# Decoder layer: output projection ahead of the attention product, and the block writes of the queries issued by ScalarE

## The chip, the cores and the metric

One core of one Trainium2 chip runs the whole program. The metric is the device time of one execution in microseconds; the number that counts is the median of three runs.

## The reference

A post-norm decoder layer in float32 on x of shape (8, 128, 512), that is 8 sequences of 128 tokens with 512 channels:

```python
x = layernorm(x + self_attention(x))            # its attention runs over the 8 sequences
x = layernorm(x + cross_attention(x, ctx))      # the part that the change touches
x = layernorm(x + mixture_of_3_experts(x))      # tanh, gelu, silu; two chosen per sequence

def cross_attention(x, ctx):                    # 32 query heads of 128, 8 key/value heads
    q = rmsnorm((x @ q_w.T) by head, q_norm_w)
    k = rmsnorm((ctx @ k_w.T) by head, k_norm_w); v = (ctx @ v_w.T) by head
    p = softmax(q @ k.T / sqrt(128) + mask)     # each key head serves 4 query heads
    return (p @ v, heads side by side) @ o_w.T
```

## The kernel before

The program is written engine by engine: each engine has one hand-written list of operations, in order, and semaphores say what an operation waits for. An engine stands still at a wait, with all that is listed behind it.

First come self-attention, keys and values (to about 145 us in the profile). The middle is cross-attention in 64 steps (`NT`), one for each pair of key head `g` and sequence `b`; step t handles 4 query heads of 128 tokens. At the end come the feed-forward experts in 6 units (from about 645 us), overlapped at the seam with the last steps. Products are made of float32 values split in a high and a low part, three matmuls for one, so nearly each tile needs a copy (high part, ScalarE or POOL) and a subtraction (low part, VectorE or POOL) before TensorE reads it.

What one step t passes through:
- TensorE `queries(t)`: 12 matmuls of 512 columns (L1366 to L1368) into one of two banks. VectorE `block_q(t)` transposes the bank in 32x32 blocks into `q_b` (L1019), the SP queue writes `q_b` to DRAM in four DMAs, `q_out(t)` (L406), and reads it back turned, `q_in(t)`, into `q_t` (L414). ScalarE `square_q(t)` takes the sums of squares from the bank (L768), VectorE `mean_q` (L1013) and POOL (L518) make `q_rstd` of them.
- TensorE `scores(t)` (L1378). VectorE `scores(t)` scales and masks into `sx` (L1031) and takes the row maximum (L1036). ScalarE `exps(t)` (L775), VectorE `row_recip` (L1040), ScalarE `normalise(t)` (L783). VectorE `block_probs(t)` blocks `sx` into `p_b` (L1046). There is one `sx` and one `p_b`: the next scores wait until `p_b` is written.
- SP `p_out(t)` writes `p_b` to DRAM (L421), `p_in(t)` reads it back turned in four DMAs into `pt` (L430), once the write has landed. ScalarE `save_p(t)` makes `pt_hi`, VectorE `p_rest(t)` makes `pt_lo` (L874).
- TensorE `attend(t)`: 3 matmuls (L1228). ScalarE `save_attention(t)` makes `at_hi`, VectorE `attention_rest(t)` makes `at_lo`. TensorE `project_out(t)`: 12 matmuls (L1400 to L1402). VectorE `add_o(t)` adds them to `x` (L1056).

Each engine's loop runs over i and handles several t at once. TensorE's loop is scores(i), attend(i - 2), queries(i + 3), project_out(i - 2). VectorE's is mean_q(i + 1), scores(i), attention_rest(i - 2), row_recip(i), block_q(i + 3), block_probs(i), p_rest(i - 1), add_o(i - 2). ScalarE's is save_attention(i - 2), exps(i), normalise(i), save_p(i - 1), square_q(i + 3). SP's is p_out(i), q_out(i + 3), p_in(i), q_in(i + 3), then now and then a load of weights (`load_wq`, `load_wo`); all DMAs of the kernel are SP's. POOL splits these weights (`split_wq`, `split_wo`) and the values (`split_v`) and makes the `q_rstd`.

In the last steps the layer norm of the sequences that are done (`stats_when_added`, `ln_apply`, `ln_rsqrt` on POOL), their transposes for the feed-forward part (`turn_x2`, `save_x2`, `x2_rest`) and the first expert's first products (`before_activation`, `activate`) are put between.

Of the kernel before, what the change touches and what calls it, by code (L numbers as in the profile page):

```python
# [164 lines left out]
def build(nc, x_nat, x_cols, x_rows, ctx_t, mask, wq_t, wkv_t, wo_t, qn_w, kn_w,  # L165
          gate_wt, gate_last, gate_bias, w1, b1_t, w2, b2, out, q_dram, p_dram):
    with ExitStack() as stack:
# [170 lines left out]
        def _(sp):  # L338
# [60 lines left out]
            def q_out(t):  # L399

                n = t % 2
                sp.wait_ge(s.q_blocked, t + 1)
                after(sp, s.q_in_dma[n], 16 * (t // 2))
                blocks = q_dram[n].rearrange("h (j c) (i r) -> i c (h j) r", j=NB, i=NB)
                for i in range(NB):
                    sp.dma_start(blocks[i], q_b[NR * i:NR * i + NR, n, :].rearrange("p (n r) -> p n r", r=NR)  # L406
                                 ).then_inc(s.q_out_dma[n], 16)

# [36 lines left out]
            q_out(0)  # L445
            q_in(0)
            load_wo(2)
            q_out(1)
            q_in(1)
            load_wo(3)  # L450
            q_out(2)
            q_in(2)
            for i in range(NT):
                g, j = i // B, i % B
                p_out(i)
                if i + 3 < NT:
                    q_out(i + 3)
# [7 lines left out]
                if j == 2 and g < G - 1:  # L465
                    load_wo(4 * g + 4)
                if j == 3 and g < G - 1:
                    load_wo(4 * g + 5)
# [29 lines left out]
        def _(pool):  # L498
# [125 lines left out]
            for i in range(NT):  # L624
# [8 lines left out]
                if j == 1:  # L633
                    split_v(g, 1)
                    if g:
                        split_wo(4 * g + 2)
                        split_wo(4 * g + 3)
# [10 lines left out]
                if last and j >= 2:  # L648
# [4 lines left out]
                    ln_rsqrt(3 + j - 2, j - 2)  # L653

            split_ff(6, 7)
            ln_rsqrt(9, 6)
            split_ff(7, 8)
            ln_rsqrt(10, 7)
            split_ff(8, 12)
# [9 lines left out]
        def _(act):  # L669
# [90 lines left out]
            def square_q(t):  # L760

                act.wait_ge(s.q_blocked, t + 1)
                after(act, s.q_mean, t - 1)
# [48 lines left out]
            for i in range(NT):  # L812
                if i >= 2:
                    save_attention(i - 2)
                exps(i)
# [5 lines left out]
                if i >= NT - 4:  # L821
                    if i == NT - 4:
                        act.wait_ge(s.v_lo_done, 2 * G)
                    save_x2(i - NT + 4)
                    row_sum(i - NT + 4)
            save_x2(4)
            row_sum(4)
            save_p(LAST - 1)

# [14 lines left out]
            save_attention(LAST - 1)  # L844
            save_p(LAST)
            activate(0, 1)
            save_x2(5)
            row_sum(5)
            save_attention(LAST)
# [20 lines left out]
        def _(dve):  # L870
# [200 lines left out]
            for i in range(NT):  # L1071
                b = i - NT + 6
                if i + 1 < NT:
                    mean_q(i + 1)
                scores(i)
                if i >= 2:
                    attention_rest(i - 2)
# [447 lines left out]
```

## Time and profile before

| | |
|---|---|
| median of 3 runs | 797.06 us (792.24 to 797.47) |
| the profiled execution | 793.63 us, of which the span from first to last instruction is 791.9 us |
| TensorE matmul busy | 733.2 us (93%) |
| VectorE busy | 536.1 us (68%) |
| ScalarE busy | 435.0 us (55%) |
| POOL busy | 365.4 us (46%) |
| mean granted clock of TensorE | 0.972 |
| DMA packets' time | 50.5% of 16 engines' span |

A row of a timeline gives the start in us from the span's start, the length, the engine, the line, the operation and the tiles it writes and reads; a time in brackets is how long the engine had been idle just before, with the engine that released it. SPq is the queue of SP: the length of a DMA's row there is the time that the issue holds the queue, not the transfer. Issuing DMAs does not count as busy.

### The profile page before, as it was taken

What the parts mean: (1) busy time and instruction counts of PE and PEld (TensorE: products, weight loads), DVE (VectorE), ACT (ScalarE), POOL (GpSimd) and SP (SyncE); (2) the same over time, 40 slices, a digit from 0 to 9 for tenths busy, and PEclk for the clock granted to TensorE, in tenths of its full rate; (3) what the DMA queues carried; (4) which work ended last, traced back from release to release, by engine and by line L of the source; (5) the groups of instructions that cost most, each with busy time, mean ns of one, the idle gap of its engine ahead of it and who ended that gap; (6) DMA issues with size and microseconds to landing.
All of it is one profiled execution on the core that took longest, in us unless ns stands there. A gap on an engine that the chain in (4) does not pass through costs nothing.

```text
span 791.9 us, 12194 instructions
## 1 busy us (share of the span) xinstructions
PE 733.2 (93%) x3494; PEld 608.1 (77%) x3494; DVE 536.1 (68%) x1142; ACT 435.0 (55%) x1691; POOL 365.4 (46%) x331
## 2 busy tenths in 40 slices
PE   6999999699999999999999999999986897699996
PEld 5788788488788888888788788888775675478885
DVE  6776521567677777776776776777677699983636
ACT  4455233466667676677676677677665533222221
POOL 5453522626546546635635635644416379800101
PEclk9999999899999999999999999999997999799999
DMA  8542101667667767777667676776662422200101
GB/s 288 182 159 80 31 12 43 150 161 184 185 159 189 191 179 174 187 191 181 171 181 182 170 184 175 174 191 166 154 178 75 160 67 80 80 1 1 53 1 53
DMA packets 238498, 107.33 MB, mean 136 GB/s; under 512 B 144352, under 2 KB 212064, under 8 KB 238432
## 3 DMA queue, kind: packets, MB, share of 16 engines
q1 hardware_dynamic: 238432, 106.56, 50.5%
q8 instruction: 28, 0.46, 0.3%
q14 instruction: 38, 0.31, 0.1%
HBM read 70.85 MB, written 35.65 MB: 134 GB/s over the span
## 4 chain that ended last, share of the span: by engine, by line
DVE 31%; PE 29%; ACT 17%; DMA 8%; issue 7%; SPq 6%; POOL 1%; DVEq 0%; POOLq 0%; ACTq 0%
ACT sx L775 9%; PE bank L1228 7%; DVE sx L1031 6%; ACT sx L783 6%; PE bank L1438 5%; DVE neg_max L1036 4%; DMA pt<-p_dram 4%; DVE p_b L1046 4%; DVE x L1056 4%; PE bank L1238 3%; SPq L430 3%; PE bank L1240 3%; PE bank L1239 3%; DMA p_dram<-p_b 3%; DVE junk_b L1125 2%
## 5 line engine op out<-in xcount | busy, mean ns | idle before, releaser
L518 POOL TENSOR_TENSOR q_rstd<-q_ms,neghalf 128x4 f32<-128x4 f32 x64 | 64.6, 1009 | 205.2 <-DVE q_ms L1013 205.0
L775 ACT ACTIVATE sx<-sx,neg_max 128x128 f32<-128x128 f32 x256 | 99.8, 391 | 63.0 <-DVE neg_max L1036 63.0
L783 ACT ACTIVATE sx<-sx,rsum 128x128 f32<-128x128 f32 x256 | 82.0, 391 | 15.7 <-DVE rsum L1040 15.7
L1046 DVE STREAM_TRANSPOSE p_b<-sx 128x512 f32<-128x512 f32 x64 | 45.5, 712 | 47.8 <-ACT sx L783 47.8
L1378 PEld LDWEIGHTS bank<-k_t,q_t 128*128 128x128 f32 x512 | 68.0, 194 | 10.5 <-DMA q_t<-q_dram 5.5
L1031 DVE SCALAR_TENSOR_TENSOR sx<-bank,q_rstd,mask_sb 128x128 f32<-128x128 f32 x256 | 71.7, 341 | 3.7 <-POOL q_rstd L518 3.4
L1378 PE MATMUL bank<-k_t,q_t 128*128 128x128 f32 x512 | 68.7, 278 | 4.7 <-DVE sx L1031 3.9
L518 POOL TENSOR_TENSOR rstd<-ve,neghalf 128x1 f32<-128x1 f32 (+1 forms) x18 | 11.8, 654 | 132.6 <-DVE ve L982 127.0
L671 ACT ACTIVATE at_hi<-bank 128x512 fp32r<-128x512 f32 x64 | 38.4, 599 | 61.8 <-PE bank L1228 61.8
L1366 PE MATMUL bank<-wq_hi_a,x_hi 128*128 128x512 f32 x176 | 69.5, 395 | 0.0
L768 ACT ACTIVATE junk<-bank 128x128 f32<-128x128 f32 x256 | 65.9, 267 | 6.5 <-DVE q_b L1019 6.5
L1400 PE MATMUL bank<-wo_hi_a,at_hi 128*128 128x512 f32 x176 | 69.2, 393 | 0.0
L1401 PE MATMUL bank<-wo_lo_a,at_hi 128*128 128x512 f32 x176 | 69.2, 393 | 0.0
L1402 PE MATMUL bank<-wo_hi_a,at_lo 128*128 128x512 f32 x176 | 69.1, 393 | 0.0
L1367 PE MATMUL bank<-wq_lo_a,x_hi 128*128 128x512 f32 x176 | 69.1, 392 | 0.0
L1368 PE MATMUL bank<-wq_hi_a,x_lo 128*128 128x512 f32 x176 | 69.0, 392 | 0.0
L837 ACT ACTIVATE hid<-bank,b_sb 128x512 f32<-128x512 f32 x24 | 16.6, 690 | 83.1 <-PE bank L1228 64.4
L1040 DVE RECIPROCAL rsum<-esum 128x4 f32<-128x4 f32 x64 | 11.4, 178 | 70.4 <-ACT sx L775 70.4
L874 DVE TENSOR_TENSOR pt_lo<-pt,pt_hi 128x512 fp32r<-128x512 f32 x64 | 49.3, 771 | 11.5 <-ACT pt_hi L671 11.1
L1019 DVE STREAM_TRANSPOSE q_b<-bank 128x512 f32<-128x512 f32 x64 | 45.0, 703 | 15.9 <-PE bank L1368 15.9
L768 ACT ACTIVATION_READ_ACCUMULATOR junk<-bank 128x1 f32 x256 | 51.4, 201 | 0.0
L1438 PE MATMUL bank<-w_hi,hid_hi 128*128 128x512 f32 x96 | 40.8, 425 | 11.2 <-DVE hid_lo L874 11.1
(178 smaller groups left out, 2056.0 us busy)
## 6 DMA issues: line engine op xcount, KB each, us to landing
q_dram<-q_b SPq DMA_DIRECT2D x256, 64.0 KB, 2.3
q_t<-q_dram SPq DMA_DIRECT2D x64, 256.0 KB, 2.9
p_dram<-p_b SPq DMA_DIRECT2D x64, 256.0 KB, 2.3
pt<-p_dram SPq DMA_DIRECT2D x256, 64.0 KB, 2.0
raw<-wq_t SPq DMA_DIRECT2D x32, 256.0 KB, 3.1
raw<-wo_t SPq DMA_DIRECT2D x32, 256.0 KB, 3.1
raw<-w SPq DMA_DIRECT2D x24, 256.0 KB, 2.7
cols<-x_cols SPq DMA_DIRECT2D x8, 256.0 KB, 3.1
```

The source lines that it names most:

```text
L518: return pool.tensor_tensor(dst, src, neghalf[:, 0:n], ALU.pow)
L768: ins = act.activation(junk[:, bass.ts(h, P)], pb[Q_BANKS[t % 2]][:, bass.ts(h, P)], ACT.Square, accum_out=q_ss[:, t % 2, h:h + 1])
L775: ins = act.activation(sx[:, h, :], sx[:, h, :], ACT.Exp, bias=neg_max[:, h:h + 1], accum_out=esum[:, h:h + 1])
L783: ins = act.activation(sx[:, h, :], sx[:, h, :], ACT.Copy, scale=rsum[:, h:h + 1])
L1031: ins = dve.scalar_tensor_tensor(out=sx[:, h, :], in0=pb[0][:, bass.ts(h, P)], scalar=q_rstd[:, t % 2, h:h + 1], in1=mask_sb[:], op0=ALU.m ...
L1046: dve.transpose(out=p_b[:].rearrange("p (j h r) -> p h j r", j=NB, h=R), in_=sx[:].rearrange("p h (j c) -> p h j c", j=NB)).then_inc(s.p_b ...
L1366: pe.matmul(bank_, x_hi[:, k, tok], hi, start=(k == 0), stop=False)
L1367: pe.matmul(bank_, x_hi[:, k, tok], lo, start=False, stop=False)
L1378: ins = pe.matmul(pb[0][:, bass.ts(h, P)], q_t[:, t % 2, h, :], k_t[:, g, bass.ts(b, P)], start=True, stop=True)
L1400: pe.matmul(pb[4][:], at_hi[:, h, :], hi, start=(h == 0), stop=False)
L1401: pe.matmul(pb[4][:], at_hi[:, h, :], lo, start=False, stop=False)
L1438: ins = pe.matmul(pb[Y_BANKS[t]][:], w[:, m, bass.ts(t, P)], r[e][:, m, :], start=(m == 0 and i == 0), stop=(finish and i == 2))
```

## The change

Three things are changed together.
- TensorE's loop becomes scores(i), project_out(i - 3), attend(i - 2), queries(i + 3): the output projection stands one step later and ahead of the attention product. The lists of the other engines follow: VectorE's loop is now mean_q(i + 1), scores(i), add_o(i - 3), row_recip(i), attention_rest(i - 2), block_probs(i), block_q(i + 3), p_rest(i - 1); ScalarE's is exps(i), save_attention(i - 2), normalise(i), save_p(i - 1), square_q(i + 3).
- `q_out` is gone from SP. The same four DMAs stand at the head of ScalarE's `square_q(t)`, behind its wait for `q_blocked` and a wait for the reading of two steps ago, and ahead of the squares.
- Loads and splits of `wo` and `v`, the layer norms and the seam to the feed-forward part move by one step; one more projection, product and transpose stands behind the loop.

```diff
@@ -396,16 +396,6 @@
                 after(sp, s.wo_lo_done, m - 1)
                 sp.dma_start(raw[:, 2 + m % 2, :], wo_t[m]).then_inc(s.wo_dma[m % 2], 16)
 
-            def q_out(t):
-
-                n = t % 2
-                sp.wait_ge(s.q_blocked, t + 1)
-                after(sp, s.q_in_dma[n], 16 * (t // 2))
-                blocks = q_dram[n].rearrange("h (j c) (i r) -> i c (h j) r", j=NB, i=NB)
-                for i in range(NB):
-                    sp.dma_start(blocks[i], q_b[NR * i:NR * i + NR, n, :].rearrange("p (n r) -> p n r", r=NR)
-                                 ).then_inc(s.q_out_dma[n], 16)
-
             def q_in(t):
 
                 n = t % 2
@@ -442,19 +432,14 @@
             load_wo(1)
             for m in range(2, 6):
                 load_wq(m)
-            q_out(0)
             q_in(0)
             load_wo(2)
-            q_out(1)
             q_in(1)
             load_wo(3)
-            q_out(2)
             q_in(2)
             for i in range(NT):
                 g, j = i // B, i % B
                 p_out(i)
-                if i + 3 < NT:
-                    q_out(i + 3)
                 p_in(i)
                 if i + 3 < NT:
                     q_in(i + 3)
@@ -462,9 +447,9 @@
                     load_wq(4 * g + 6)
                 if j == 1 and g < G - 1:
                     load_wq(4 * g + 7)
-                if j == 2 and g < G - 1:
+                if j == 3 and g < G - 1:
                     load_wo(4 * g + 4)
-                if j == 3 and g < G - 1:
+                if j == 4 and g < G - 1:
                     load_wo(4 * g + 5)
                 if j == 4 and g < G - 2:
                     load_wq(4 * g + 8)
@@ -630,11 +615,11 @@
                     pool.wait_ge(s.v_saved, 2 * B)
                 if j == 0 and not last:
                     split_wq(4 * g + 5)
-                if j == 1:
+                if j == 2 and g:
+                    split_wo(4 * g + 2)
+                    split_wo(4 * g + 3)
+                if j == 3:
                     split_v(g, 1)
-                    if g:
-                        split_wo(4 * g + 2)
-                        split_wo(4 * g + 3)
                 if j == 4 and not last:
                     split_wq(4 * g + 6)
                     split_wq(4 * g + 7)
@@ -645,18 +630,20 @@
                     split_wo(4 * g + 5)
                 if j == 7 and g < G - 2:
                     split_wq(4 * g + 8)
-                if last and j >= 2:
+                if last and j >= 3:
                     if j == 5:
                         pool.wait_ge(s.q_done, NT)
                     if j >= 5:
                         split_ff(2 * (j - 5), 2 * (j - 5) + 2)
-                    ln_rsqrt(3 + j - 2, j - 2)
+                    ln_rsqrt(3 + j - 3, j - 3)
 
             split_ff(6, 7)
+            ln_rsqrt(8, 5)
+            split_ff(7, 8)
             ln_rsqrt(9, 6)
-            split_ff(7, 8)
+            split_ff(8, 9)
             ln_rsqrt(10, 7)
-            split_ff(8, 12)
+            split_ff(9, 12)
             pool.wait_ge(s.s_done, NT)
             split_ff(12, 20)
             pool.wait_ge(s.o_done, NT)
@@ -760,6 +747,12 @@
             def square_q(t):
 
                 act.wait_ge(s.q_blocked, t + 1)
+                n = t % 2
+                after(act, s.q_in_dma[n], 16 * (t // 2))
+                blocks = q_dram[n].rearrange("h (j c) (i r) -> i c (h j) r", j=NB, i=NB)
+                for i in range(NB):
+                    act.dma_start(blocks[i], q_b[NR * i:NR * i + NR, n, :].rearrange("p (n r) -> p n r", r=NR)
+                                  ).then_inc(s.q_out_dma[n], 16)
                 after(act, s.q_mean, t - 1)
                 after(act, s.q_squared, t)
                 if t == 0:
@@ -810,22 +803,23 @@
             square_q(2)
 
             for i in range(NT):
+                exps(i)
                 if i >= 2:
                     save_attention(i - 2)
-                exps(i)
                 normalise(i)
                 if 1 <= i < LAST:
                     save_p(i - 1)
                 if i + 3 < NT:
                     square_q(i + 3)
-                if i >= NT - 4:
-                    if i == NT - 4:
+                if i >= NT - 3:
+                    if i == NT - 3:
                         act.wait_ge(s.v_lo_done, 2 * G)
-                    save_x2(i - NT + 4)
-                    row_sum(i - NT + 4)
...
@@ -1069,49 +1064,53 @@
                 ln_stats(b)
 
             for i in range(NT):
-                b = i - NT + 6
+                b = i - NT + 5
                 if i + 1 < NT:
                     mean_q(i + 1)
                 scores(i)
+                if i >= 3:
+                    add_o(i - 3)
+                row_recip(i)
+                if b >= 1:
+                    ln_apply(2 + b, b - 1)
                 if i >= 2:
                     attention_rest(i - 2)
-                if b >= 1:
-                    ln_apply(2 + b, b - 1)
-                row_recip(i)
+                block_probs(i)
                 if i + 3 < NT:
                     block_q(i + 3)
-                block_probs(i)
                 if 1 <= i < LAST:
                     p_rest(i - 1)
-                if i >= NT - 4:
-                    x2_rest(i - NT + 4)
-                if i >= 2:
-                    add_o(i - 2)
                 if b >= 0:
                     stats_when_added(b)
+                if i >= NT - 3:
+                    x2_rest(i - NT + 3)
 
 
             def hid_rest(unit, m):
...
@@ -1413,14 +1412,14 @@
 
             for i in range(NT):
                 scores(i)
+                if i >= 3:
+                    project_out(i - 3)
                 if i >= 2:
                     attend(i - 2)
                 if i + 3 < NT:
                     queries(i + 3)
-                if i >= NT - 4:
-                    turn_x2(i - NT + 4)
-                if i >= 2:
-                    project_out(i - 2)
+                if i >= NT - 3:
+                    turn_x2(i - NT + 3)
 
 
             def before_activation(unit, m):
@@ -1441,15 +1440,17 @@
                     ins.then_inc(s.y_done, 1)
 
 
+            project_out(LAST - 2)
+            turn_x2(3)
+            attend(LAST - 1)
+            before_activation(0, 0)
+            project_out(LAST - 1)
             turn_x2(4)
-            before_activation(0, 0)
-            attend(LAST - 1)
+            attend(LAST)
             before_activation(0, 1)
-            project_out(LAST - 1)
+            project_out(LAST)
             turn_x2(5)
-            attend(LAST)
             before_activation(0, 2)
-            project_out(LAST)
             turn_x2(6)
             before_activation(0, 3)
             turn_x2(7)
```

## Rows read from the trace of the kernel before

**Rows 1.** Busy time by stretch: stretch, length, PE, PEld, DVE, ACT, POOL, granted clock.
```profile
300.00:350.00 50.00, 49.49 (x245) 41.56 (x244) 36.23 (x85) 35.31 (x153) 25.42 (x23) 1.00 0.71 183
```
**Rows 2.** Tile p_b: durations in ns, first and last start; all, then 199 to 560.
```profile
L1046 DVE STREAM_TRANSPOSE p_b<-sx x64: 668/712/716, 145.2 to 620.7; 128x512 f32<-128x512 f32 x64
...
L1046 DVE STREAM_TRANSPOSE p_b<-sx x50: 711/712/716, 199.9 to 558.0; 128x512 f32<-128x512 f32 x50
```
**Rows 3.** Timeline of VectorE over one undisturbed step.
```profile
199.88 0.71 DVE L1046 STREAM_TRANSPOSE p_b<-sx 128x512 f32<-128x512 f32 x1 [0.73 <-ACT sx L783]
200.52 0.65 DVE L874 TENSOR_TENSOR pt_lo<-pt,pt_hi 128x512 fp32r<-128x512 f32 x1
201.09 0.68 DVE L1056 TENSOR_TENSOR x<-x,bank 128x512 f32<-128x512 f32 x1
201.69 0.16 DVE L1013 TENSOR_SCALAR q_ms<-q_ss 128x4 f32<-128x4 f32 x1
201.75 1.12 DVE L1031 SCALAR_TENSOR_TENSOR sx<-bank,q_rstd,mask_sb 128x128 f32<-128x128 f32 x4
202.91 0.69 DVE L1036 TENSOR_REDUCE neg_max<-sx 128x4 f32<-128x512 f32 x1
...
205.41 0.70 DVE L1019 STREAM_TRANSPOSE q_b<-bank 128x512 f32<-128x512 f32 x1
206.85 0.71 DVE L1046 STREAM_TRANSPOSE p_b<-sx 128x512 f32<-128x512 f32 x1 [0.73 <-ACT sx L783]
```
**Rows 4.** Timeline of ScalarE over the same step.
```profile
199.76 0.62 ACT L671 ACTIVATE pt_hi<-pt 128x512 fp32r<-128x512 f32 x1
200.28 0.25 ACT L768 ACTIVATE junk<-bank 128x128 f32<-128x128 f32 x1
...
201.19 0.20 ACT L768 ACTIVATION_READ_ACCUMULATOR junk<-bank 128x1 f32 x1
...
203.63 0.41 ACT L775 ACTIVATE sx<-sx,neg_max 128x128 f32<-128x128 f32 x1 [0.73 <-DVE neg_max L1036]
...
205.10 0.19 ACT L775 ACTIVATION_READ_ACCUMULATOR sx<-sx,neg_max 128x1 f32 x1
205.53 1.28 ACT L783 ACTIVATE sx<-sx,rsum 128x128 f32<-128x128 f32 x4 [0.24 <-DVE rsum L1040]
```
**Rows 5.** Waits from 200 to 550: us in total, times, longest.
```profile
ACT pt_hi L671 <- DMA pt<-p_dram: 10.2, 14, 1.6
```
**Rows 6.** Timeline of SP's queue, three groups of four writes.
```profile
137.28 1.94 SPq L406 DMA_DIRECT2D q_dram<-q_b  x4
...
303.45 0.33 SPq L421 DMA_DIRECT2D p_dram<-p_b  x1
303.87 2.06 SPq L406 DMA_DIRECT2D q_dram<-q_b  x4
306.03 2.63 SPq L430 DMA_DIRECT2D pt<-p_dram  x4
...
583.52 2.89 SPq L406 DMA_DIRECT2D q_dram<-q_b  x4
```
**Rows 7.** DMA issues on the page: line, count, KB each, median us to landing.
```profile
q_dram<-q_b SPq DMA_DIRECT2D x256, 64.0 KB, 2.3
...
p_dram<-p_b SPq DMA_DIRECT2D x64, 256.0 KB, 2.3
pt<-p_dram SPq DMA_DIRECT2D x256, 64.0 KB, 2.0
```
**Rows 8.** Line 406: length of one issue in ns, shortest, median, longest.
```profile
L406 SPq DMA_DIRECT2D q_dram<-q_b x256: 312/506/1297, 129.1 to 593.5; - x128
```
**Rows 9.** Timeline of TensorE, first matmuls after a wait.
```profile
593.21 0.50 PE L1228 MATMUL bank<-pt_hi,v_hi 128*128 128x512 f32 x1 [1.37 <-DVE pt_lo L874]
...
598.97 0.80 PE L1400 MATMUL bank<-wo_hi_b,at_hi 128*128 128x512 f32 x1 [3.05 <-DVE at_lo L874]
```

## What I expect of the change

> **What bounds the kernel now.** I looked first at the busy time by stretch. From 200 to 550 us the kernel repeats one step per (head group, batch) pair, and TensorE is busy 49.5 of 50 us there at a granted clock of 1.00, the 2.4 GHz level [rows 1]. That reads like a kernel bound by TensorE, but TensorE's busy time includes overlap, so I asked next how long a step is. The transposes of the probabilities (`p_b`) mark it: 64 of them start between 145.2 and 620.7; 50 of them between 199.9 and 558.0, which is 49 intervals of 358.1 / 49 = 7.31 us. The seven intervals before take 54.7 us (7.81 each), the seven after 62.7 (8.96 each) [rows 2].
>
> Third, VectorE and ScalarE in order of time, in a step where nothing was late. From one `p_b` to the next is 206.85 - 199.88 = 6.97 us, with no gap that either engine could close [rows 3, 4]. The tile `sx` has one buffer, so scores, maximum, exponential, normalisation and blocking follow each other, and VectorE puts work between `p_b` and the next scores. Count from the first exponential, E = 203.63: normalisation at E + 1.90 (205.53), `p_b` at + 3.22 (206.85), then by the spacings of the step before: `pt_lo` 0.64 later, the addition to `x` 0.57, `q_ms` 0.60, scores 0.06, maximum 1.16, next exponential 0.72. Together 6.97. TensorE kept up in that step, so it needs no more than 6.97 either: two near-equal bounds, and a mean 0.34 above both. Where the 0.34 goes is seen in the waits: 14 of 48 `pt_hi` copies waited for the probabilities to come back from DRAM, up to 1.6 us each [rows 5].
>
> **What the change removes.** SP loses the four writes `q_out`, which stand between its `p_out` and `p_in`. The reads began 2.58 us after the start of `p_out` (303.45 to 306.03) [rows 6], where that write lands after 2.3 [rows 7]: about 0.3 us saved in an ordinary step. TensorE now does the output projection of i - 3 ahead of the attention product of i - 2, which gives the returning probabilities some 2.4 us more (twelve matmuls at 49.49 / 245 = 0.20 us [rows 1]). Both attack the 0.34 us, no more: 49 x 0.34 = 17 us is the whole of it.
>
> **What it adds to ScalarE.** Each step now runs: exponentials, `save_attention`, normalisation, `save_p`, wait for `q_blocked`, four DMA issues, squares. From E:
> - The last accumulator read of the exponentials starts at + 1.47 (205.10), lasts 0.19, and a following operation starts about 0.1 before its end (`pt_hi` is 0.62 long, the next starts 0.52 after it) [rows 4]: `at_hi` at 1.57.
> - `at_hi`, the same kind of copy as `pt_hi`, gives the engine free after about 0.5: normalisation at 2.07, not 1.90. The reciprocal is hidden under it.
> - `p_b` 1.32 after that: 3.39. VectorE now does `block_q` behind `block_probs`, not ahead of it: `q_b` at 3.39 + 0.64 = 4.03, 0.70 long [rows 3], done at 4.73; handed over at 4.76. `save_p` fits in ahead of it.
> - Four issues: S, below.
> - Squares: 0.91 from the first to the last accumulator read (200.28 to 201.19) and 0.09 until the next operation can start [rows 4], with 0.03 of hand-over.
>
> So ScalarE's round is 4.76 + S + 1.03 = 5.79 + S. The `sx` round, without S, is: `p_b` 3.39, `q_b` 4.03, `pt_lo` 4.67, `q_ms` 5.24 (the addition to `x` has moved under the exponentials, at no cost), scores 5.30, maximum 6.46, exponential 7.18. Against 6.97 it grows by 0.21: `save_attention` between exponentials and normalisation costs 0.17, the swap of `block_q` for `add_o` 0.04.
>
> **S.** No row shows ScalarE issuing a DMA, so the price is bounded by SP. A write takes SP 312 ns at least, 506 in the median, 1297 at most [rows 8]. Below: four at the minimum with three gaps of 0.05, 1.40 us. Above: the longest group of four read, 2.89. With nothing just ahead, four took 1.94; in the ordinary step 2.06 [rows 6]. I take 2.07: the same four transfers, straight behind each other, and the SP group that started from rest was hardly shorter. The round is then 7.86, 0.68 above the `sx` round and 0.89 above what TensorE needs. On SP these 2 us lay in the wait for `p_out`; on ScalarE nothing covers them, since `q_blocked` opens them and the squares and the next exponentials stand behind them in the same queue. VectorE waits for the exponentials, and TensorE for `at_lo`.
>
> The Trainium skill says otherwise ("DMA: Bandwidth & Descriptors", section "Issuing engines are not separate DMA queues"): issuing from several engines saves only the sequencer's time to issue, which is usually small against the DMA. Taken as small, S would vanish, the step would be 7.18, and the sum below would end near 785. This trace does not agree that it is small: four issues of 2.06 us against a landing after 2.3 [rows 6, 7].
>
> **Late next?** The return of the probabilities: `p_b` ends at 3.39 + 0.71 = 4.10, `p_out` lands at 6.43, the last of four reads starts about 1.45 later and lands after 2.0: 9.9. `save_p` wants it about when normalisation ends, 7.86 + 3.25 = 11.1. So 1.2 us of slack where there was none, and the 0.34 is gone, but under a longer round. TensorE will wait about 0.9 us in each step. After a wait of 1.37 us its first matmul took 0.50, after one of 3.05 it took 0.80 [rows 9]; 0.9 should leave the clock up. POOL's splits and SP's loads are moved by one step along with the projection they follow, so I charge nothing; uncovered, a late split would stop the projection by one pair of POOL operations per group.
>
> **The sum**, against the profiled execution's own 793.6 us (791.9 span and 1.7 around it; the median of the three runs is 797.06, 0.4% higher). The 49 intervals: 49 x (7.86 - 7.31) = + 27. The first seven: 7 x (7.86 - 7.81) = + 0.4. The last seven average 8.96, so the new round does not set them; the layer norms on VectorE do, and one late return less is worth 0 to 5: - 3. Prologue and feed-forward part: 0. Result 793.6 + 27 + 0.4 - 3 = 818 us, slower by 3.1%.
>
> **The rivals.**
> - *The issues cost ScalarE little* (other side). If it hands the writes on while it computes, the `sx` round binds: 7.18, 49 x (-0.13) = - 6, so 785 (-1.1%). It decides below S = 1.57, where the sum is zero. For it: SP's shortest issue, 312 ns, gives S = 1.40 and also about 785. Against it: the squares cannot start before the issues are through in order, and no group of four here is under 1.9. Chance 0.12.
> - *In between*, S of 1.4 to 1.73: 785 to 801, no difference that counts. Chance 0.13. It also holds the case that the change only trades one late wait for another.
> - *The two issuers hinder each other.* ScalarE's writes (4.76 to 6.83 in the round) reach into SP's four reads (from 6.43), and the loads of weights come next. For it: a group of 2.89 us and single issues up to 1.3 us on SP alone [rows 6, 8]. At S = 2.89 the round is 8.68: 49 x 1.37 = + 67, less 2.6, 858 us. Decides above S = 2.5. Chance 0.13.
>  The Trainium skill ("Perfetto Trace Analysis", section "DMA Instruction — HWDGE (DVE, Sync)") describes a descriptor generator locked for exclusive use during an issue, with the lock wait inside the shown duration; no row here has two issuers at once.
>
> **Chances and range.** Forecast (S from 1.73 to 2.5) 0.62: 801 to 838, likeliest 808 to 835. A measurement here tells about 1% from no change. Slower by over 1%: forecast and collision, 0.75. Within 1%: 0.13. Faster by over 1%: 0.12. The range for 8 in 10 takes in both bounds of S: 785 to 860.
>
> **What would show it.** In the profile after: ScalarE's queue shows four issues per step, about 2 us, behind `q_b` and ahead of the squares; the interval of `p_b` is near 7.86; exponentials no longer wait for `neg_max`, since `neg_max` is done some 0.7 us early; TensorE waits for `at_lo` at the projection, about 0.9 us a step; waits of `pt_hi` for its DMA all but vanish. Wrong, if the issues overlap the squares, if `p_b` intervals stay at 7.2 or less, or if exponentials still wait for `neg_max`: then the `sx` round binds, and the forecast falls with S.

## The result, and the profile after

The changed kernel takes 827.34 us (median of 4 runs, 826.28 to 828.13) against 794.65 us before (median of 4, 792.21 to 797.47). The ratio is 1.0423, with a 95% interval of 1.0397 to 1.045: slower by 4.2%. The profiled execution has a span of 826.3 us, 34.4 more than before.

The page after: busy time by engine, the head of the chain that ended last, and the row of `p_out` among the DMA issues, with its median time to landing.

```profile
PE 738.5 (89%) x3494; PEld 607.5 (74%) x3494; DVE 526.5 (64%) x1142; ACT 418.2 (51%) x1691; POOL 361.0 (44%) x331
...
ACT 31%; PE 24%; DVE 17%; ACTq 14%; issue 9%; DMA 3%; POOL 1%; SPq 1%; DVEq 0%; POOLq 0%
...
p_dram<-p_b SPq DMA_DIRECT2D x64, 256.0 KB, 2.1
```

ScalarE's busy share is only 51%, yet its instructions (31%) and its queue (14%) make 45% of the chain that sets the end. Issuing is not counted as busy, so the share of busy time hides the bound.

The stretch that answers to [rows 1] (same columns), and tile `p_b` from 199 to 600, for [rows 2]:

```profile
300.00:350.00 50.00, 46.56 (x223) 38.40 (x223) 33.19 (x79) 29.94 (x139) 24.61 (x23) 1.00 0.69 171
```

```profile
L1041 DVE STREAM_TRANSPOSE p_b<-sx x51: 711/711/714, 203.2 to 598.9; 128x512 f32<-128x512 f32 x51
```

TensorE now idles 3.4 us in 50, at the same full clock. The step is (598.9 - 203.2) / 50 = 7.91 us, where it was 7.31 [rows 2].

One step after, for [rows 4] and [rows 3]: the timeline of ScalarE, then of VectorE.

```profile
302.55 0.42 ACT L768 ACTIVATE sx<-sx,neg_max 128x128 f32<-128x128 f32 x1
...
304.10 0.60 ACT L658 ACTIVATE at_hi<-bank 128x512 fp32r<-128x512 f32 x1
304.57 1.28 ACT L776 ACTIVATE sx<-sx,rsum 128x128 f32<-128x128 f32 x4
305.74 0.64 ACT L658 ACTIVATE pt_hi<-pt 128x512 fp32r<-128x512 f32 x1
307.23 2.03 ACTq L754 DMA_DIRECT2D q_dram<-q_b  x4
309.36 0.28 ACT L761 ACTIVATE junk<-bank 128x128 f32<-128x128 f32 x1 [2.98 <-issue]
...
310.38 0.42 ACT L768 ACTIVATE sx<-sx,neg_max 128x128 f32<-128x128 f32 x1
```

```profile
305.88 0.71 DVE L1041 STREAM_TRANSPOSE p_b<-sx 128x512 f32<-128x512 f32 x1 [0.47 <-ACT sx L776]
306.52 0.67 DVE L1014 STREAM_TRANSPOSE q_b<-bank 128x512 f32<-128x512 f32 x1
...
308.91 0.69 DVE L1031 TENSOR_REDUCE neg_max<-sx 128x4 f32<-128x512 f32 x1
```

The maximum is ready at 309.60, and the exponentials that use it start at 310.38, behind the squares, which stood behind the issues. The waits from 200 to 550 (us in total, times, longest), and one matmul that had waited for `at_lo`, for [rows 5] and [rows 9]:

```profile
ACT junk L761 <- issue: 134.1, 44, 3.5
...
PE bank L1399 <- DVE at_lo L869: 26.3, 44, 1.0
...
ACT pt_hi L658 <- DMA pt<-p_dram: 0.9, 2, 0.5
```

```profile
305.47 0.50 PE L1399 MATMUL bank<-wo_hi_a,at_hi 128*128 128x512 f32 x1 [0.50 <-DVE at_lo L869]
```

The waits of `pt_hi` for the returning probabilities are gone: 0.9 us where [rows 5] had 10.2. In their place ScalarE does no computing in every step from the end of `pt_hi` to the squares, 134.1 / 44 = 3.0 us: in the step shown 0.85 until `q_b` is there (306.38 to 307.23), then the four issues.

Where the 34.4 us of span went, by the starts of `p_b` and the end of the span:

| stretch | before | after | difference | forecast |
|---|---|---|---|---|
| to the first `p_b` | 145.2 | 146.0 | + 0.8 | 0 |
| steps 0 to 7 | 54.7 | 57.2 | + 2.5 | + 0.4 |
| steps 7 to 56 | 358.1 | 387.5 | + 29.4 | + 27 |
| steps 56 to 63 | 62.7 | 58.2 | - 4.5 | - 3 |
| behind the last `p_b` | 171.2 | 177.4 | + 6.2 | 0 |

The last row is the seam between attention and feed-forward part. From the last `p_b` to the first product of the expert gate (`junk<-x,gate_b`) it took 645.5 - 620.7 = 24.8 us before and 684.6 - 648.9 = 35.7 after, 10.9 more, of which 4.7 came back later. This stretch by busy time (columns as in [rows 1]), before and after:

```profile
620.70:645.50 24.80, 23.66 (x109) 18.92 (x108) 17.60 (x30) 13.24 (x27) 13.03 (x13) 0.98 0.35 118
```

```profile
648.90:684.60 35.70, 27.58 (x122) 21.78 (x120) 20.90 (x34) 14.39 (x30) 19.86 (x20) 0.95 0.32 103
```

3.9 us of the 10.9 are TensorE's own work (13 more matmuls lie behind the last `p_b` in the new order); its idle time rose from 1.1 to 8.1. The timelines of POOL and VectorE show what it waited for:

```profile
652.72 0.55 POOL L503 TENSOR_TENSOR rstd<-ve,neghalf 128x1 f32<-128x1 f32 x1
660.29 1.04 POOL L510 TENSOR_TENSOR w_hi<-raw,ones 128x512 fp32r<-128x512 f32 x1 [7.02 <-DMA raw<-w]
...
662.63 0.55 POOL L503 TENSOR_TENSOR rstd<-ve,neghalf 128x1 f32<-128x1 f32 x1
...
663.22 1.25 DVE L982 TENSOR_SCALAR x<-x,mv,rstd 128x512 f32<-128x512 f32 x1 [5.79 <-POOL rstd L503]
```

POOL's list has `ln_rsqrt(8, 5)` behind `split_ff(6, 7)`, whose weights SP loads only after the last `p_in` and the gate's weights. VectorE's layer norm waits 5.79 us for that `rstd`, and `pt_lo` stands behind it. Before, POOL had done this `rstd` ahead of the same split.

### The profile page after: what moved, and what is told of

It reads as the page before. It is cut to its first block, busy times and chain, and to the rows that moved or that the text cites. A ratio compares the mean times of both kernels' runs of the same rounds, so it can differ in the third digit from the quotient of the medians.

```text
span 826.3 us, 12192 instructions
## 1 busy us (share of the span) xinstructions
PE 738.5 (89%) x3494; PEld 607.5 (74%) x3494; DVE 526.5 (64%) x1142; ACT 418.2 (51%) x1691; POOL 361.0 (44%) x331
## 4 chain that ended last, share of the span: by engine, by line
ACT 31%; PE 24%; DVE 17%; ACTq 14%; issue 9%; DMA 3%; POOL 1%; SPq 1%; DVEq 0%; POOLq 0%
ACTq L754 14%; ACT sx L768 11%; ACT sx L776 9%; ACT junk L761 8%; PE bank L1227 5%; DVE q_b L1014 5%; PE bank L1437 4%; PE bank L1239 3%; PE bank L1238 3%; PE bank L1237 3%; DVE junk_b L1124 2%; ACT at_hi L658 2%; DVE junk L1124 2%; DVE x L1186 2%; DVE hid_lo L869 1%
## 5 line engine op out<-in xcount | busy, mean ns | idle before, releaser
L1399 PE MATMUL bank<-wo_hi_a,at_hi 128*128 128x512 f32 x176 | 73.8, 419 | 23.1 <-DVE at_lo L869 23.1
L1041 DVE STREAM_TRANSPOSE p_b<-sx 128x512 f32<-128x512 f32 x64 | 45.5, 712 | 31.2 <-ACT sx L776 31.2
L1399 PEld LDWEIGHTS bank<-wo_hi_a,at_hi 128*128 128x128 f32 x176 | 33.2, 189 | 36.3 <-DVE at_lo L869 30.3
L869 DVE TENSOR_TENSOR at_lo<-bank,at_hi 128x512 fp32r<-128x512 f32 x64 | 44.2, 691 | 18.3 <-ACT at_hi L658 18.3
L768 ACT ACTIVATION_READ_ACCUMULATOR sx<-sx,neg_max 128x1 f32 x256 | 52.8, 206 | 0.0
L1014 DVE STREAM_TRANSPOSE q_b<-bank 128x512 f32<-128x512 f32 x64 | 43.3, 676 | 12.2 <-PE bank L1367 12.2
```

Of the source, the lines that this page charges most:

```text
L768: ins = act.activation(sx[:, h, :], sx[:, h, :], ACT.Exp, bias=neg_max[:, h:h + 1], accum_out=esum[:, h:h + 1])
L1014: dve.transpose(out=q_b[:, t % 2, :], in_=pb[Q_BANKS[t % 2]][:]).then_inc(s.q_blocked, 1)
L1399: pe.matmul(pb[4][:], at_hi[:, h, :], hi, start=(h == 0), stop=False)
```

## The experiments

The explanations that stood against each other: the order gains a little and the four issues on ScalarE cost their own time (theory A in the texts below); the new order itself costs (C); the DMAs of two issuers hinder each other (B). The kernels were run on the same chips as the kernel before, whose medians beside them were 791.54 (first four), 793.66 (next four) and 791.39 us (last three). "Step" is first to last `p_b` start between 199 and 600 over the intervals; "landing" is the median from issue to landing of `p_out` in that stretch (the 7.31 of [rows 2] is to 558 only); "seam" is the last `p_b` to the first gate product.

| kernel | us | ratio (95%) | step | landing | seam |
|---|---|---|---|---|---|
| before | 794.65 | | 7.37 | 2.4 | 24.8 |
| after | 827.34 | 1.0423 (1.0397 to 1.045) | 7.91 | 2.1 | 35.7 |
| e1_order_alone | 790.62 | 0.9973 (0.9952 to 0.9994) | 7.32 | 2.7 | 35.5 |
| e2_writes_alone | 804.38 | 1.0158 (1.0129 to 1.0186) | 7.52 | 3.0 | 24.7 |
| e3_blockq_first | 805.9 | 1.0171 (1.0141 to 1.0201) | 7.53 | 3.2 | 36.4 |
| e4_seam | 823.8 | 1.0409 (1.0382 to 1.0436) | 7.91 | 2.1 | 31.2 |
| f1_quarter | 781.97 | 0.9868 (0.9827 to 0.9908) | 7.20 | 2.7 | 35.8 |
| f2_double | 966.72 | 1.2199 (1.2147 to 1.2251) | 10.15 | 2.1 | 36.0 |
| b2_at_first | 784.95 | 0.9904 (0.9868 to 0.9941) | 7.23 | 2.6 | 31.0 |
| b3_q_behind_p | 828.33 | 1.0449 (1.0415 to 1.0484) | 8.01 | 3.3 | 29.7 |
| d3_three_on_act | 803.54 | 1.0148 (1.0113 to 1.0182) | 7.50 | 2.2 | 36.4 |
| d2_two_on_act | 787.01 | 0.9918 (0.9884 to 0.9953) | 7.25 | 2.3 | 35.6 |
| g1_split_best | 788.82 | 0.9963 (0.9944 to 0.9983) | 7.32 | 2.2 | 30.8 |

**The order alone.** The changed kernel, with the four writes back on SP:

```diff
                 p_out(i)
+                if i + 3 < NT:
+                    q_out(i + 3)
                 p_in(i)
...
-                for i in range(NB):
-                    act.dma_start(blocks[i], q_b[NR * i:NR * i + NR, n, :].rearrange("p (n r) -> p n r", r=NR)
-                                  ).then_inc(s.q_out_dma[n], 16)
```

> The new order alone; the four writes are SP's again, between p_out and p_in. Theory A (ScalarE stands still during the four issues, behind block_q, and its round sets the step): without them the sx round binds, 7.2 to 7.35 us between two p_b in the middle, against 7.91 in the changed kernel; the loss at the seam to the feed-forward part (p_b of step 63 to the first gate product 35.7 us against 24.8 before) stays; total 786 to 800. Rival B (a second issuing queue slows the transfers or the issues): the same as A here, since there is one issuer. Rival C (the order itself costs: save_attention between exponentials and normalisation, block_q behind block_probs): the step stays near 7.8, total 815 to 827.

790.62 us, 0.3% below before, as A expected; C falls. Its step of 7.32 is 0.05 under that of before, and its seam is as long as that of the changed kernel, so what the steps gain the seam takes back. The new order did not free it of late probabilities either (waits of `pt_hi`, 200 to 550):

```profile
ACT pt_hi L673 <- DMA pt<-p_dram: 17.9, 22, 1.7
```

**The writes alone.** The kernel before, with the four writes in `square_q` of ScalarE, in the old order:

```diff
-                if i + 3 < NT:
-                    q_out(i + 3)
...
                 act.wait_ge(s.q_blocked, t + 1)
...
+                for i in range(NB):
+                    act.dma_start(blocks[i], q_b[NR * i:NR * i + NR, n, :].rearrange("p (n r) -> p n r", r=NR)
+                                  ).then_inc(s.q_out_dma[n], 16)
```

> The order before, with only the four writes moved to ScalarE. There block_q stands ahead of block_probs, so q_blocked is there when save_p is done. Theory A: ScalarE's round is about 3.1 to save_p, 0.4 until the first issue, 2.05 of issues, 0.1 and 1.0 of squares, 0.5 of save_attention, 7.1; beside the sx round of 6.97, so the step is 7.1 to 7.3, no seam loss, total 783 to 797. Rival B (two issuers): step 7.8, total 815 or more. Rival C (order): as before or a little better, 790 to 797.

804.38 us and a step of 7.52, above A's forecast: a miss. The queues of ScalarE and SP, in order of time, show part of why:

```profile
306.21 2.03 ACTq L752 DMA_DIRECT2D q_dram<-q_b  x4
...
306.92 0.33 SPq L411 DMA_DIRECT2D p_dram<-p_b  x1
...
309.93 2.75 SPq L420 DMA_DIRECT2D pt<-p_dram  x4
```

In the old order `block_q` stands ahead of `block_probs`. The issues start sooner, and the step is shorter than in the changed kernel (7.52 against 7.91), but the query writes are in flight when `p_out` starts. The reads could begin 309.93 - 306.92 = 3.0 us after the start of `p_out`; in the changed kernel, where `p_out` goes first, it was 2.1 (its landing in the table). This does not show as longer waits of `pt_hi` (9.8 us in 16 times from 200 to 550, before 10.2 in 14). Two other things differ from the kernel before: the four issues took 2.3 us in the mean, 2.1 in the changed kernel; and the exponentials waited for the maximum only 17 times in this stretch, before all 48 times, so in the other steps ScalarE came last. How the 0.15 us of step over the kernel before divides among these was not separated.

**Only `block_q` ahead again.**

```diff
-                block_probs(i)
                 if i + 3 < NT:
                     block_q(i + 3)
+                block_probs(i)
```

> The changed kernel with one line moved: on VectorE block_q(i + 3) stands ahead of block_probs(i), so that the issues can begin when save_p is on its way, not 1.4 us after normalisation. Theory A: ScalarE's round falls from 7.83 to about 6.8, the sx round of about 7.2 binds; step 7.2 to 7.35, total 788 to 803 (with the seam loss). Rival B (two issuers): step and total hardly move, 818 to 827. Rival C (order, by save_attention between exponentials and normalisation and the late step): also hardly moves.

805.9 us: 21 us back, with a step of 7.53, nearly the same as in e2_writes_alone and again above A's forecast. ScalarE and SP, then the waits of `pt_hi`:

```profile
306.69 2.30 ACTq L754 DMA_DIRECT2D q_dram<-q_b  x4
...
307.28 0.33 SPq L411 DMA_DIRECT2D p_dram<-p_b  x1
...
311.00 2.76 SPq L420 DMA_DIRECT2D pt<-p_dram  x4
```

```profile
ACT pt_hi L658 <- DMA pt<-p_dram: 16.7, 25, 1.9
```

So the place of `block_q` decides which price is paid. Behind `block_probs`, the whole issue lies in ScalarE's round. Ahead of it, part of the issue is covered (it starts 0.30 us after the start of `pt_hi`, at 306.39, where the changed kernel has 1.49), but `p_out` lands after 3.2 us, not 2.1, `pt_hi` waits, and the issues themselves grow longer. From 200 to 550 the four took 2.6 us in the mean, in the changed kernel 2.1; 55 of 186 issues lasted over 0.7 us, there 10 of 176. The median of one, 523 ns here and 528 there, hides this. Two rounds of ScalarE in a row, neither with a wait of `pt_hi`:

```profile
280.63 0.42 ACT L768 ACTIVATE sx<-sx,neg_max 128x128 f32<-128x128 f32 x1
...
284.15 3.29 ACTq L754 DMA_DIRECT2D q_dram<-q_b  x4
...
288.55 0.42 ACT L768 ACTIVATE sx<-sx,neg_max 128x128 f32<-128x128 f32 x1
...
292.06 2.28 ACTq L754 DMA_DIRECT2D q_dram<-q_b  x4
...
295.46 0.42 ACT L768 ACTIVATE sx<-sx,neg_max 128x128 f32<-128x128 f32 x1
```

They are 7.92 and 6.91 us long, both 4.63 + S. The price of the issue on ScalarE is thus not fixed by the number of writes alone.

**The seam.** In the changed kernel, the `rstd` of the layer norm ahead of the splits in POOL's list:

```diff
-            split_ff(6, 7)
             ln_rsqrt(8, 5)
-            split_ff(7, 8)
+            split_ff(6, 7)
             ln_rsqrt(9, 6)
-            split_ff(8, 9)
+            split_ff(7, 8)
             ln_rsqrt(10, 7)
...
```

> The changed kernel with POOL's list at the seam mended: ln_rsqrt(8, 5) ahead of split_ff(6, 7), and the two behind it likewise, so that a layer norm does not wait behind a weight that has still to be loaded. If the seam's loss is that wait (VectorE waits 5.8 us for rstd there), p_b of step 63 to the first gate product falls from 35.7 us to 25 to 29, the steps stay at 7.9, total 817 to 823. If the loss is only the one more projection and product behind the loop, nothing moves: 826 to 828.

823.8 us, a little above the forecast; the seam falls by 4.5 us to 31.2, less than expected. The total does not show the gain clear of the noise (ratio 1.0409 against 1.0423, with intervals that overlap); the seam in the profile does. Its busy time, as shown above for before and after:

```profile
649.20:680.40 31.20, 27.37 (x122) 21.81 (x120) 19.42 (x35) 14.29 (x30) 18.15 (x18) 0.95 0.35 109
```

TensorE's idle time falls from 8.1 to 3.8 us, so the wait for POOL is shown as the cause of 4.3 of the 7.0 us of added idle time. What keeps the other 2.7 was not tried.

**Fewer bytes.** e3_blockq_first, with each write cut to a quarter of its columns from step 2 on; the rest of the queries is never written, so the scores are not those of the layer:

```diff
+                w = 16 if t < 2 else 4
                 for i in range(NB):
-                    act.dma_start(blocks[i], q_b[NR * i:NR * i + NR, n, :].rearrange("p (n r) -> p n r", r=NR)
+                    act.dma_start(blocks[i][:, 0:w, :], q_b[NR * i:NR * i + NR, n, 0:NR * w].rearrange("p (n r) -> p n r", r=NR)
                                   ).then_inc(s.q_out_dma[n], 16)
```

> e3_blockq_first, but from step 2 on each of the four writes carries only a quarter of its columns (4 of 16 blocks); what q_in reads for the rest is stale, so the scores are not those of the reference. The number of issues on ScalarE is unchanged. In e3_blockq_first p_out landed after 3.2 us (median) against 2.1 in the changed kernel, and the step was 7.53. If the bytes of the query writes, in flight ahead of p_out, make it late, p_out lands after 2.1 to 2.5 and the step falls to 7.2 to 7.35, total 788 to 798. If it is the issuing itself (two issuers in each other's way), the landing stays near 3.2 and the step near 7.5. Four issues: 1.9 to 2.1 us if their price does not hang on the bytes, 1.3 to 1.5 if it does.

781.97 us, below the forecast; the step falls from 7.53 to 7.20. The landing of `p_out` falls from 3.2 to 2.7, between the two forecasts: what is in flight ahead of `p_out` accounts for about half of its delay beyond the 2.1 of the changed kernel, and the other half is not explained. The issues fall more than their median shows (456 ns against 523): four take 1.9 us in the mean, 0.7 less than in e3_blockq_first, while the waits of `pt_hi` hardly fall (15.8 us in 22 times against 16.7 in 25). So with the same two issuers the issues are no longer long. How the gain divides between issue and landing was not separated, nor were bytes and packets, which fell together. A typical group of four took 1.81 us, against 2.28 to 3.29 in the rows of e3_blockq_first:

```profile
305.15 1.81 ACTq L755 DMA_DIRECT2D q_dram<-q_b  x4
```

**Twice the issues.** The changed kernel, with each write issued twice, the second time to a spare place in DRAM:

```diff
-                for i in range(NB):
-                    act.dma_start(blocks[i], q_b[NR * i:NR * i + NR, n, :].rearrange("p (n r) -> p n r", r=NR)
-                                  ).then_inc(s.q_out_dma[n], 16)
+                again = q_dram[2 + n].rearrange("h (j c) (i r) -> i c (h j) r", j=NB, i=NB)
+                for out_ in (blocks, again):
+                    for i in range(NB):
+                        act.dma_start(out_[i], q_b[NR * i:NR * i + NR, n, :].rearrange("p (n r) -> p n r", r=NR)
+                                      ).then_inc(s.q_out_dma[n], 16)
...
```

> The changed kernel with the four writes issued a second time, to a second scratch tensor in DRAM, so that ScalarE makes eight issues per step. Theory A (round of ScalarE 5.8 + S, nothing covers S): S grows from 2.03 to 4.1 to 4.3, the step of 7.91 to 9.9 to 10.3, total 950 to 975. If issues overlapped ScalarE's computing, or if the step hung on something else, the step would stay under 8.5 and the total under 865.

966.72 us, within A's forecast. ScalarE's timeline:

```profile
303.41 0.63 ACT L658 ACTIVATE pt_hi<-pt 128x512 fp32r<-128x512 f32 x1
304.90 4.25 ACTq L756 DMA_DIRECT2D q_dram<-q_b  x8
309.25 0.28 ACT L763 ACTIVATE junk<-bank 128x128 f32<-128x128 f32 x1 [5.21 <-issue]
...
313.46 0.63 ACT L658 ACTIVATE pt_hi<-pt 128x512 fp32r<-128x512 f32 x1
```

Eight issues take 4.25 us, twice 2.03 and a little, and the round is 313.46 - 303.41 = 10.05 = 5.80 + 4.25.

**Three and two of the writes on ScalarE.** The changed kernel, with `q_out` back on SP between `p_out` and `p_in` for the last one or the last two of the four writes (three on ScalarE shown):

```diff
+                for i in range(3, NB):
+                    sp.dma_start(blocks[i], q_b[NR * i:NR * i + NR, n, :].rearrange("p (n r) -> p n r", r=NR)
+                                 ).then_inc(s.q_out_dma[n], 16)
...
-                for i in range(NB):
+                for i in range(3):
                     act.dma_start(blocks[i], q_b[NR * i:NR * i + NR, n, :].rearrange("p (n r) -> p n r", r=NR)
```

> The changed kernel with one of the four writes given back to SP (between p_out and p_in), three left on ScalarE. Theory A (ScalarE's round is 5.86 + S in the undisturbed step, 7.83 at S = 2.03 with hand-over, and it binds as long as it is above the sx round of 7.2): S about 1.5, round 7.3 to 7.4, step 7.35 to 7.5 against 7.91, total 793 to 804 (with the seam loss). If what counts is only that a second queue carries the query writes, the step stays at 7.7 or more, total 812 or more.

> The changed kernel with two of the four writes on SP and two on ScalarE. Theory A: S about 1.0, ScalarE's round 6.9, below the sx round of 7.2, so that the remaining issues cost nothing: step 7.2 to 7.35, total 786 to 793, no more than one write less than d3_three_on_act would give by halves; below S of about 1.35 the gain stops. If the cost ran on with the number of issues, the step would be 6.95 and the total 773.

With three, 803.54 us, within A's forecast, and the same sum again: 307.32 - 299.89 = 7.43 = 5.80 + 1.63.

```profile
299.89 0.64 ACT L673 ACTIVATE pt_hi<-pt 128x512 fp32r<-128x512 f32 x1
301.38 1.63 ACTq L769 DMA_DIRECT2D q_dram<-q_b  x3
...
307.32 0.63 ACT L673 ACTIVATE pt_hi<-pt 128x512 fp32r<-128x512 f32 x1
```

With two, 787.01 us, 0.8% below before and within A's forecast. S is 1.07 and ScalarE's round would be 5.80 + 1.07 = 6.87, but in this step it is 304.98 - 297.90 = 7.08, and the mean step is 7.25: the `sx` round binds (forecast 7.18, here 7.08). e1_order_alone, with no write on ScalarE, also takes 7.08 in most of its steps, so below S of about 7.08 - 5.80 = 1.3 fewer issues gain nothing more. The probabilities return nearly without waits of `pt_hi` (200 to 550):

```profile
297.90 0.40 ACT L783 ACTIVATE sx<-sx,neg_max 128x128 f32<-128x128 f32 x1 [0.39 <-DVE neg_max L1046]
...
302.58 1.07 ACTq L769 DMA_DIRECT2D q_dram<-q_b  x2
...
304.98 0.40 ACT L783 ACTIVATE sx<-sx,neg_max 128x128 f32<-128x128 f32 x1
```

```profile
ACT pt_hi L673 <- DMA pt<-p_dram: 4.6, 4, 1.4
```

**Three attempts at a better version.** The first is e1_order_alone with POOL's order of e4_seam, and with `save_attention` ahead of the exponentials again:

```diff
+            ln_rsqrt(8, 5)
             split_ff(6, 7)
-            ln_rsqrt(8, 5)
...
-                exps(i)
                 if i >= 2:
                     save_attention(i - 2)
+                exps(i)
```

> e1_order_alone with the seam of e4_seam, and with save_attention(i - 2) back ahead of exps(i) on ScalarE. The sx round then loses the copy between exponentials and normalisation, 0.17 of 7.2 us; the attention product is there in time, since TensorE is nearly a step ahead. Theory A: step 7.1 to 7.25 (7.32 in e1_order_alone), total 778 to 786. If save_attention then waits for TensorE ahead of the exponentials, the step is 7.3 or more and the total 786 to 792.

784.95 us, 1.0% below before, as forecast, and the lowest median here of a kernel that does the whole computation (its interval overlaps with that of d2_two_on_act). The seam is 4.5 us shorter than in e1_order_alone and the step 0.08; the two edits were not run apart.

The second is b2_at_first with the query writes behind `p_in` in SP's list:

```diff
...
                 p_out(i)
-                if i + 3 < NT:
-                    q_out(i + 3)
+                if i + 2 < NT:
+                    q_in(i + 2)
                 p_in(i)
                 if i + 3 < NT:
-                    q_in(i + 3)
+                    q_out(i + 3)
```

> b2_at_first with SP's list turned to p_out(i), q_in(i + 2), p_in(i), q_out(i + 3): the reads of the probabilities no longer stand behind the query writes, and p_out is not in flight with them. In e1_order_alone 22 of 48 pt_hi copies waited for their DMA and p_out landed after 2.7 us. Expected: p_out lands after 2.1 to 2.3, hardly a wait of pt_hi, step 6.98 to 7.1, total 768 to 778. If TensorE's own pace is the bound by then, the step stops near 7.0 whatever the waits; if the later q_in makes the scores late, TensorE waits for q_t and the step is above 7.2.

828.33 us, a clear miss. SP's queue, and the waits of `pt_hi`:

```profile
312.45 1.99 SPq L406 DMA_DIRECT2D q_dram<-q_b  x4
...
315.57 0.38 SPq L421 DMA_DIRECT2D p_dram<-p_b  x1
...
319.20 1.74 SPq L430 DMA_DIRECT2D pt<-p_dram  x4
```

```profile
ACT pt_hi L671 <- DMA pt<-p_dram: 62.0, 38, 3.7
```

Here one engine issues everything, and `p_out` lands after 3.3 us all the same, with the query writes and loads of weights ahead of it. Two issuers are therefore not needed for a late `p_out`, as the rival of two issuers would have it; what is in flight ahead of it is enough. The larger part of the loss is another, though: `p_out` also starts late, since it stands behind the query writes and the loads in SP's list. From 200 to 550 it starts 1.8 us after the end of `p_b` in the mean, in b2_at_first 0.05 us, while it lands only 0.7 us later than there (3.3 against 2.6).

The third is d2_two_on_act with both edits of b2_at_first.

> d2_two_on_act with the two mends of b2_at_first (POOL's seam, save_attention ahead of exps). Two issues fewer on SP let p_in begin as soon as p_out has landed, and two on ScalarE fit under the sx round. Against b2_at_first (step 7.23, 784.95 us, 29 of 48 pt_hi copies waiting for their DMA, 21.7 us): step 7.1 to 7.2, total 776 to 784. If the writes of two queues, in flight behind p_out, make the returning probabilities as late as before, it is the same as b2_at_first within 0.5%.

788.82 us, a miss: the step is 7.32, above the 7.25 of d2_two_on_act. ScalarE's timeline, with the four squares just ahead of the first row:

```profile
305.54 0.61 ACT L672 ACTIVATE at_hi<-bank 128x512 fp32r<-128x512 f32 x1
306.01 0.42 ACT L782 ACTIVATE sx<-sx,neg_max 128x128 f32<-128x128 f32 x1
```

With issues on ScalarE, `save_attention` between squares and exponentials lies in ScalarE's own round, which binds again: 6.87 with the 0.50 of that copy, less the 0.17 that it no longer costs between exponentials and normalisation, is 7.20, and most steps take 7.21 to 7.23. Its exponentials wait for the maximum once in 350 us. In b2_at_first ScalarE has time to spare there: it waits for TensorE ahead of `at_hi`, 33.2 us in 49 times from 200 to 550.

## Why the prediction came out as it did

The forecast was 818 us against the profiled 793.6, that is + 24.4; the span grew by 34.4. The middle of the kernel went as worked out; two terms that were taken as nothing or nearly nothing were not.

*ScalarE's round, 5.79 + S.* This held to within 0.08 us at each point. From the first exponential at 302.55, forecast and measured: `at_hi` 1.57, 1.55; normalisation 2.07, 2.02; `p_b` 3.39, 3.33; `q_b` 4.03, 3.97; issues 4.76, 4.68; squares 6.83, 6.81; next exponential 7.86, 7.83. The runs with three, four and eight issues give 5.80 + S within 0.01.

*S = 2.07.* Measured 2.03, in a step where nothing was late, and 2.11 in the mean from 200 to 550. One issue costs ScalarE 309 ns at least and 528 in the median, as SP paid [rows 8]:

```profile
L754 ACTq DMA_DIRECT2D q_dram<-q_b x256: 309/528/1083, 128.8 to 626.3; - x128
```

Most rounds are 7.80 to 7.84 us; about one in four is 8.0 to 8.3, and in nearly all of these the four issues took 2.2 to 2.5. The mean is 7.91 = 5.80 + 2.11. That is the 2.4 us by which the term of + 27 was too small (49 intervals by 0.05). SP's price carried over here because the writes start behind `p_out`; the same four cost ScalarE 2.6 in the mean where they start ahead of it (e3_blockq_first). The prediction weighed a collision of the writes with SP's reads, but not their place ahead of or behind `p_out`, so that S came out so close is in part luck.

*The rivals.* That the issues cost little is refuted by the step and by the dose: 1.63, 2.03 and 4.25 us of issue come back in full. That the two issuers hinder each other did not happen in the changed kernel, where `p_out` goes ahead of ScalarE's writes and lands after 2.1; it does show where `block_q` stands ahead: `p_out` lands after 3.0 and 3.2, and the four issues take 2.3 and 2.6 us in the mean (e2_writes_alone, e3_blockq_first). With a quarter of the bytes they take 1.9 (f1_quarter), so this goes with what is in flight, not with the number of issuers. One bound was summed wrongly: S of 2.5 gives 839 us, not 838.

The Trainium skill ("DMA: Bandwidth & Descriptors", section "Issuing engines are not separate DMA queues") says that DMAs of all issuing engines interleave on the same 16 engines. The rows agree: `p_out` on SP lands after 3.2 us behind ScalarE's writes, and after 3.3 behind SP's own. It also calls the issue usually small beside the DMA; here four issues of 2.03 us stood against a landing after 2.1, and they came back in full in the step.

*Late returns and the waits for `at_lo`.* The waits of `pt_hi` vanished as expected (0.9 us in 350). TensorE's waits for `at_lo` were forecast at 0.9 us a step; measured 26.3 / 44 = 0.6. The clock stayed up at 1.00, and the first matmul took 0.50.

*Ahead of the first `p_b`, 0.* Measured + 0.8. e1_order_alone has its first `p_b` at 146.1 too, with all writes on SP, so the writes do not explain it; it was not followed further.

*The first seven steps, + 0.4.* Measured + 2.5. The mean of 7.81 that the prediction took for these intervals hid two kinds: the first `p_b` interval is 10.06 us long before and 9.96 after (VectorE's scores wait 3.4 us there for POOL's `q_rstd`, in both), and the other six average (54.7 - 10.06) / 6 = 7.44 before. The new round sets only these six: 6 x (7.86 - 7.44) = + 2.5.

*The feed-forward part, 0, and "POOL's splits and SP's loads are moved by one step along with the projection they follow, so I charge nothing".* This is the step that failed: + 6.2 at the end of the span, and + 10.9 in the seam itself. The splits were weighed only as late for the projection that uses them. What had not been followed is what stands behind a split in POOL's list: an `rstd`, for which VectorE's layer norm waits, with `pt_lo` behind that. e1_order_alone shows the long seam without any write on ScalarE (35.5), and e2_writes_alone the short one with all of them there (24.7), so it belongs to the order, not to the issues; e4_seam shows that the place of the `rstd` accounts for 4.5 us of it.

*The last seven steps, - 3.* Measured - 4.5. Part of this is work moved behind the last `p_b` (the 13 matmuls of the seam), so the two terms belong together.

## What to carry to other kernels

A DMA issued by an engine that also computes is an instruction of that engine's round: count issues by their length in the queue's rows, find what covers them, and add in full what nothing covers, even where the busy share of the engine is near half. Before moving such a write, look at what is in flight ahead of the transfer that the next step waits for: behind the four writes it landed 0.9 to 1.1 us later here, and the issues grew longer as well. Weigh that against the place in the issuing engine's list: the kernel with the writes first was still the faster of the two (805.9 us against 827.34), since more of its issue was covered. Judge issues by their sum over many steps, as the median of one can hide the long ones. When a list of steps is shifted by one, read each list at its end as well, with what stands behind every wait there.

## What the runs showed of the hardware

The cost of the issues went with the number of DMAs more than with their bytes: a quarter of the bytes took four issues from 2.6 to 1.9 us in the mean (median of one 523 and 456 ns), and twice the issues took 4.25 us for 2.03. It also went with what else was in flight: the same four writes took 2.1 us behind `p_out` and 2.6 ahead of it. The landing of one 256 KB write, 2.1 us when it goes first, is 3.0 to 3.3 when the four writes of 64 KB are ahead of it, whichever engine issued them (on SP, in b3_q_behind_p, with loads of weights ahead as well). With one, two or four of these writes right behind it on SP it is 2.2, 2.3 and 2.4 to 2.7.

With eight issues TensorE waited for `at_lo` in nearly every step (34 times from 200 to 550), up to 3.5 us, and its granted clock fell, which it did nowhere from 200 to 550 in the changed kernel, with waits up to 1.0 us. Two stretches of f2_double (columns as in [rows 1]):

```profile
300.00:350.00 50.00, 39.18 (x165) 31.79 (x165) 25.99 (x60) 23.64 (x109) 14.49 (x14) 0.90 0.67 151
...
500.00:550.00 50.00, 36.03 (x175) 29.76 (x174) 25.24 (x60) 24.16 (x110) 20.58 (x19) 1.00 0.68 157
```

A mean of 0.90 of 2.4 GHz means that part of the stretch ran at the lower level of 1.2 GHz. The step is 10.1 us in both stretches (by `p_b`, 303.6 to 344.0 and 506.6 to 547.0 in four intervals each), since ScalarE sets it. Why the clock was whole from 500 to 550, with such waits too (14.0 us in 5 times, 10.8 in 5 in the other stretch), stays open.
